# Weights of a recommendation tower in four transfers of 32 partitions, one in flight at a time, in place of one of 128

## Chip, cores and metric

The kernel runs on all 8 cores of one Trainium2 chip. Each core takes 256 of the 2048 samples and the cores exchange nothing. The metric is the device time in microseconds of the slowest core; smaller is better.

## What is computed

For each sample 26 rows of 128 values are looked up, one from each of 26 tables (`ids` says which). With the dense features `x` (128 values) they give the products of every pair:

```python
e = stack([tbl_f[ids[:, f]] for f in range(26)], axis=1)      # (2048, 26, 128)
sd = einsum('bfd,bd->bf', e, x)                               # 26 products with x
ss = einsum('bfd,bgd->bfg', e, e)                             # 26 x 26, the 325 pairs above the diagonal are used
h = concatenate([x, sd, pairs, x], axis=1)                    # 607 columns
h = maximum(h @ W_top1 + b_top1, 0)                           # 512
h = maximum(h @ W_top2 + b_top2, 0)                           # 256
y = h @ W_top3                                                # 1
```

All is float32.

## The kernel before

The 256 samples of a core are two halves (s = 0, 1) of 128. The work has three stages, which overlap.

**Look-up in small tables.** Ten of the tables (`ONE_HOT`) are loaded whole, 512 KB each, into `small_raw`, by SyncE (lines 294 and 296), with two in flight (`TABLES_AHEAD`): before table t it waits for table t - 2. VectorE and ScalarE make one-hot matrices and split the tables in a high and a low part (lines 370, 375, 421, 427), TensorE multiplies them (line 574), ScalarE copies the results into `ET` (line 445).

**Look-up by gather.** The other 16 tables stay in memory. GpSimd issues 32 indirect DMAs (line 333), each of 128 rows of 512 bytes, in order: sets (0, 0) to (0, 3) of the first half, then (1, 0) to (1, 3) of the second, four gathers a set. Between many of them it fills a dummy tile (`pause`, line 338), which paces it. Each set has one semaphore `rows_in[s][g]`. TensorE transposes a set in `turn(s, g)` (line 585) once its four gathers have landed, and ScalarE copies it into `ET` (line 451).

**Products and tower.** `grams(s, g)` (line 601) makes the products of 32 samples (16 matmul records in the trace); VectorE (line 381) and ScalarE (line 458) each copy two of their four blocks into `gram`, which lies over `small_raw`. When a half is complete, SyncE, and for the second half ScalarE too, carry strips of it by DMA into `z` (lines 310, 474). Then `layer_1_dense(s)` (line 608: W_top1's rows for `x`), `layer_1(s)` (line 616: the pairs, from `z`), `layer_2(s)` (line 626) and `layer_3(s)` (line 638); VectorE adds biases and cuts at zero (line 384), and ScalarE does the last of these (line 462) and writes `y` (line 466).

All weights and biases lie side by side in one tile `w_all` of 128 partitions and 4104 columns, 2052 KB, laid out on the host, and one DMA on SyncE loads it (line 300). It is issued after the wait of line 299, that is once the last gather of the first half has landed, so behind all ten tables. Since `x` is twice in the tower's input, VectorE first adds two blocks of W_top1 (line 403, `w1_dense` plus `w1_again`); this is the first use of the weights, and `layer_1_dense(0)` on TensorE waits for it (`w1_summed`).

Every engine takes its instructions in program order, and the program's order is written by hand. Around the change:

- SyncE: the ten tables, the weights, strips of half 0 (after all copies of half 0), strips of half 1, the output.
- VectorE: copies of sets (0, 0) to (0, 3), the wait for the weights (line 402), the sum (line 403), copies (1, 0) and (1, 1), `layer_1_out(0)`, copies (1, 2) and (1, 3), and so on.
- ScalarE: waits for the weights only ahead of `layer_2_out_last()`, near the end.
- TensorE, after the look-ups:

```python
            grams(0, 0)
            grams(0, 1)
            turn(1, 0)
            grams(0, 2)
            grams(0, 3)
            grams(1, 0)
            turn(1, 1)
            pe.wait_ge(w1_summed, 1)
            layer_1_dense(0)
            grams(1, 1)
            turn(1, 2)
            layer_1(0)
            grams(1, 2)
            turn(1, 3)
            layer_1_dense(1)
            grams(1, 3)
```

Of the kernel before, what the change touches and what calls it, by code (L numbers as in the profile page):

```python
# [7 lines left out]
P = 128  # L8
# [65 lines left out]
def strip_rows(c):  # L74

    at = 0
    for i0, n, j0, m in CHUNK_STRIPS[c]:
        yield at, i0, n, j0, m
        at += n * m
# [62 lines left out]
B1_AT = W3_AT + L2_BLOCKS  # L142
B2_AT = B1_AT + L1_BLOCKS
W_COLS = B2_AT + L2_BLOCKS


def lay_out_weights(w1, b1, w2, b2, w3):
# [7 lines left out]
def build(nc, x_t, ids, small, table, weights, out):  # L155
    with ExitStack() as ctx:
        def sb(name, shape, dt=F32):
            return ctx.enter_context(nc.sbuf_tensor(name, shape, dt))
# [4 lines left out]
        def sem(name):  # L163
            return ctx.enter_context(nc.semaphore(name))
# [20 lines left out]
        z = sb("z", [P, PAIR_CHUNKS, B])  # L185
        w_all = sb("w_all", [P, W_COLS])
        w1_pairs = w_all[:, W_PAIRS_AT:W_DENSE_AT].rearrange("p (c n) -> p c n", c=PAIR_CHUNKS)
# [4 lines left out]
        b1_sb = w_all[:, B1_AT:B2_AT]  # L192
        b2_sb = w_all[:, B2_AT:W_COLS]
        h1 = sb("h1", [P, L1_BLOCKS, B])
# [18 lines left out]
        first_in = [sem(f"first_in{h}") for h in range(2)]  # L213
        rows_in = [[sem(f"rows_in{s}_{g}") for g in range(GRAMS)] for s in range(SUBS)]
        starts_added = sem("starts_added")
        w_in = sem("w_in")
        zero_col_done = sem("zero_col_done")
        zeroed = sem("zeroed")
        minus_first_done = sem("minus_first_done")
# [34 lines left out]
        def gram_block(s, g, r):  # L254

            slot = (GRAMS * s + g) % GRAM_SLOTS * PER
            at = s * P + r * QUADS + g * PER
            return (gram[0:COLS, :, at:at + PER],
                    ps_gram[r * FPAD:r * FPAD + COLS, slot:slot + PER, r * COLS:(r + 1) * COLS].rearrange("i q j -> i j q"))


        def layer_1_bank(s, m):
            return ps_acc[:, s, m * P:(m + 1) * P]

        def layer_2_bank(s, m):
            return ps_turn[:, m, 0, :] if s == 0 else ps_gram[:, m * GROUP, :]
# [4 lines left out]
        def spread_of(t):  # L271

            return [t in ts for ts in SPREADS].index(True)
# [9 lines left out]
        @block.sync  # L283
        def _(sp):
            sp.dma_start(ids_sb[:, :], ids).then_inc(ids_in, 16)
            for t in range(OH):
                if t >= TABLES_AHEAD:

                    sp.wait_ge(small_in[t - TABLES_AHEAD] if t > TABLES_AHEAD else first_in[1], 16)
                if t == 0:  # L290

                    for h in range(2):
                        half = slice(h * HALF * D, (h + 1) * HALF * D)
                        sp.dma_start(small_raw[:, t, half], small[t, :, half]).then_inc(first_in[h], 16)
                    continue
                sp.dma_start(small_raw[:, t, :], small[t, :, :]).then_inc(small_in[t], 16)
                if t == 1:
                    sp.dma_start(x_sb[:, :], x_t).then_inc(x_in, 16)
            sp.wait_ge(rows_in[0][GRAMS - 1], 16 * SET_GATHERS)
            sp.dma_start(w_all[:, :], weights).then_inc(w_in, 16)  # L300
            for s in range(SUBS):

                sp.wait_ge(gram_out_act, 2 * GRAMS * (s + 1))
                sp.wait_ge(gram_out_dve, 2 * GRAMS * (s + 1))
                b = slice(s * P, (s + 1) * P)
                for c in range(PAIR_CHUNKS):
                    if s == 1 and c in BY_ACT:
                        continue
                    for at, i0, n, j0, m in strip_rows(c):
                        sp.dma_start(z[at:at + n * m, c, b], gram[i0:i0 + n, j0 - 1:j0 - 1 + m, b]).then_inc(z_in[s][c], 16)  # L310

            sp.wait_ge(y_done, 1)
            sp.dma_start(out.rearrange("b o -> o b"), y[:, :]).then_inc(y_out, 16)
            sp.wait_ge(y_out, 16)
# [26 lines left out]
        @block.vector  # L341
        def _(dve):
            dve.wait_ge(consts, 3)
            dve.tensor_copy(ident_h[:, :], ident[:, :]).then_inc(ident_h_done, 1)
            dve.tensor_copy(minus_first[:, :], minus_first_i[:, :]).then_inc(minus_first_done, 1)
            dve.tensor_copy(minus_chunk[:, :], minus_chunk_i[:, :]).then_inc(minus_chunk_done, 1)

            dve.wait_ge(ids_in, 16)
            dve.tensor_copy(ids_h[:, :, :].rearrange("p s t -> p (s t)"), ids_sb[:, 2 * GATHERS:]).then_inc(ids_cast, 1)

            def one_hots_first():

                dve.wait_ge(ids_spread, 1)
                dve.wait_ge(minus_first_done, 1)
                dve.tensor_scalar(ids_off[:, 0, :], id_banks[0][:, 0:B], minus_first[:, 0:1], None,
                                  ALU.add).then_inc(ids_off_first, 1)
                dve.wait_ge(ids_off_first, 1)
                for c in range(CHUNKS):
                    dve.tensor_scalar(one_hot_first[:, c, :], ids_off[:, 0, :], float(c), None,  # L359
                                      ALU.is_equal).then_inc(one_hot_first_done, 1)  # L360

            def one_hots(k):
                t = BY_VECTOR[k][0]

                dve.wait_ge(ids_off_done, spread_of(t))
                if k >= PAIR_SLOTS:

                    dve.wait_ge(looked_up, BY_VECTOR[k - PAIR_SLOTS][1] + 1)
                for c in range(CHUNKS):
                    dve.tensor_scalar(one_hot_vector[:, k % PAIR_SLOTS, :, c, :], ids_off[:, t:t + 2, :], float(c), None,  # L370
                                      ALU.is_equal).then_inc(one_hot_vector_done, 1)

            def low_part(t):
                dve.wait_ge(part_hi, t)
                dve.tensor_tensor(parts[:, (t - 1) % PART_SLOTS, 1, :], small_raw[:, t, :],  # L375
                                  parts[:, (t - 1) % PART_SLOTS, 0, :], ALU.subtract).then_inc(part_lo, 1)

            def gram_out(s, g):
                dve.wait_ge(gram_done, GRAMS * s + g + 1)
                for r in (0, 1):  # L380
                    dve.tensor_copy(*gram_block(s, g, r)).then_inc(gram_out_dve, 1)  # L381

            def biased_relu(to, source, bias):
                return dve.tensor_scalar(to, source, bias, 0.0, ALU.add, ALU.max)  # L384

            def layer_1_out(s):
                dve.wait_ge(layer_1_done, s + 1)
                for m in range(L1_BLOCKS):
                    biased_relu(h1[:, m, s * P:(s + 1) * P], layer_1_bank(s, m), b1_sb[:, m:m + 1]).then_inc(h1_out, 1)

            def layer_2_out(s, m):
                dve.wait_ge(layer_2_done, L2_BLOCKS * s + m + 1)
                biased_relu(h2[:, m, s * P:(s + 1) * P], layer_2_bank(s, m), b2_sb[:, m:m + 1]).then_inc(h2_out_dve, 1)

            one_hots_first()
            for k, pair in enumerate(BY_VECTOR):
                one_hots(k)
                for t in pair + (BY_SCALAR,) * (pair[1] == BY_SCALAR - 1):
                    low_part(t)
            for g in range(GRAMS):  # L400
                gram_out(0, g)
            dve.wait_ge(w_in, 16)
            dve.tensor_tensor(w1_dense[:, :], w1_dense[:, :], w1_again[:, :], ALU.add).then_inc(w1_summed, 1)
            gram_out(1, 0)
            gram_out(1, 1)
            layer_1_out(0)
            gram_out(1, 2)
            gram_out(1, 3)
            layer_2_out(0, 0)
            layer_2_out(0, 1)  # L410
            layer_1_out(1)
            layer_2_out(1, 1)

        @block.scalar
        def _(act):
# [44 lines left out]
            def layer_2_out_last():  # L460
                act.wait_ge(layer_2_done, L2_BLOCKS + 1)
                act.activation(h2[:, 0, P:2 * P], layer_2_bank(1, 0), ACT.Relu, bias=b2_sb[:, 0:1]).then_inc(h2_out_act, 1)  # L462
# [6 lines left out]
            def strips_out():  # L469
                act.wait_ge(gram_out_act, 2 * GRAMS * SUBS)  # L470
                act.wait_ge(gram_out_dve, 2 * GRAMS * SUBS)
                for c in BY_ACT:
                    for at, i0, n, j0, m in strip_rows(c):
                        act.dma_start(z[at:at + n * m, c, P:2 * P],
                                      gram[i0:i0 + n, j0 - 1:j0 - 1 + m, P:2 * P]).then_inc(z_in[1][c], 16)
# [52 lines left out]
            turned_out(1, 3)  # L528
            gram_out(1, 3)
            strips_out()  # L530
            act.wait_ge(w_in, 16)
            layer_2_out_last()
            layer_3_out()

# [189 lines left out]
```

## Time and profile before

| what | us |
|---|---|
| median of 3 runs | 79.81 |
| lowest and highest | 79.05, 80.78 |
| the profiled run's own time | 79.03 |
| its span on the slowest core (core 2) | 77.2 |
| spans of the other cores | 73.9 to 76.0 |
| busy on core 2: TensorE, GpSimd, ScalarE, VectorE | 62.6, 44.6, 39.0, 37.0 |

The span runs from a core's first to its last instruction in one profiled execution. The profiled run's own time is that of the same execution, measured as the others are; what lies between it and the span is start and end of the program. Times inside the span count from its start.

### The profile page before, as it was taken

The numbers are of one execution on the slowest core, as the hardware profiler recorded it, in microseconds if no ns is written. First come the engines' busy times: TensorE is split into PE (matmuls) and PEld (weight loads), VectorE is DVE, ScalarE is ACT, GpSimd is POOL, SyncE is SP. The second block draws the span as 40 slices with busy tenths as digits, with TensorE's granted clock in tenths as the row PEclk, the third lists the DMA queues.
The fourth block names the chain that finished last, engine by engine and source line by source line (L and its number), as shares of the span: only waits on it lengthen the run. The fifth ranks groups of instructions, "written<-read, shape, count | busy, mean of one in ns | idle before, by whom it ended". The sixth has DMA issues, their size and how long they took to land.

```text
span 77.2 us, 1245 instructions; the slowest of 8 cores (73.9 to 77.2 us)
## 1 busy us (share of the span) xinstructions
PE 62.6 (81%) x471; PEld 57.4 (74%) x471; DVE 37.0 (48%) x82; ACT 39.0 (51%) x63; POOL 44.6 (58%) x64
## 2 busy tenths in 40 slices
PE   5929997668999988597791399997999979679790
PEld 4718896548979877596790399996999969279650
DVE  1299948997299799980033003360304405200510
ACT  6888549990799979955133053344530533000011
POOL 4477888888887888888878887888500000000000
PEclk9999999995599999999999965999999999999999
DMA  0979799788797784298996111225310000330000
GB/s 9 171 180 348 254 216 267 250 244 216 183 250 157 195 297 127 59 238 272 285 300 174 45 34 34 66 57 99 77 34 0 0 0 0 46 74 0 0 8 1
DMA packets 4085, 10.17 MB, mean 132 GB/s; under 512 B 997, under 2 KB 2030, under 8 KB 3950
## 3 DMA queue, kind: packets, MB, share of 16 engines
q1 hardware_dynamic: 2790, 7.87, 34.8%
q0 software_dynamic: 1024, 2.10, 13.4%
q10 hardware_dynamic: 264, 0.11, 1.0%
q8 instruction: 4, 0.07, 0.3%
q14 instruction: 3, 0.02, 0.1%
HBM read 9.62 MB, written 0.00 MB: 125 GB/s over the span
## 4 chain that ended last, share of the span: by engine, by line
POOL 36%; PE 30%; DMA 16%; issue 8%; ACT 5%; DVE 2%; SPq 0%
POOL rows L333 30%; PE ps_gram L601 16%; DMA rows<-table,ids_at 10%; PE ps_acc L616 10%; POOL pause L338 5%; DMA z<-small_raw 3%; PE ps_gram L626 3%; ACT ET L451 3%; DMA ids_sb<-ids 2%; ACT small_raw L458 2%; PE ps_turn L585 1%; DVE small_raw L381 1%; DVE h L384 1%; PE ps_gram L638 1%; ACT y L466 0%
## 5 line engine op out<-in xcount | busy, mean ns | idle before, releaser
L333 POOL DMA_INDIRECT rows<-table,ids_at x32 | 35.5, 1108 | 9.0 <-POOL pause L338 6.0
L574 PE MATMUL ps_acc<-one_hot_vector,parts 128*128 128x256 f32 x128 | 19.0, 305 | 2.2 <-DVE parts L375 0.7
L574 PEld LDWEIGHTS ps_acc<-one_hot_vector,parts 128*128 128x128 f32 x128 | 17.3, 208 | 3.2 <-ACT ET L445 1.6
L601 PE MATMUL ps_gram<-ET 128*122 128x104 f32 x128 | 16.3, 289 | 1.9 <-ACT ET L451 1.0
L601 PEld LDWEIGHTS ps_gram<-ET 128*122 128x122 f32 x128 | 15.7, 205 | 2.5 <-ACT ET L451 1.4
L381 DVE COPY small_raw<-ps_gram 26x208 f32<-26x208 f32 x16 | 5.8, 363 | 19.9 <-PE ps_gram L601 19.7
L370 DVE TENSOR_SCALAR one_hot_vector<-ids_off 128x512 fp32r<-128x512 f16 x32 | 14.2, 513 | 0.0
L458 ACT ACTIVATE small_raw<-ps_gram 26x208 f32<-26x208 f32 x16 | 5.4, 338 | 15.7 <-PE ps_gram L601 15.5
L375 DVE TENSOR_TENSOR parts<-small_raw,parts 128x1024 fp32r<-128x1024 f32 x9 | 10.8, 1217 | 4.2 <-ACT parts L421 4.2
L421 ACT ACTIVATE parts<-small_raw 128x1024 fp32r<-128x1024 f32 x9 | 9.6, 1061 | 5.1 <-DMA small_raw<-small 5.1
L451 ACT ACTIVATE ET<-ps_turn 128x512 f32<-128x512 f32 x8 | 8.8, 1096 | 3.0 <-PE ps_turn L585 2.9
L585 PE MATMUL ps_turn<-ident,rows 128*128 128x128 f32 x32 | 4.9, 275 | 4.4 <-DMA rows<-table,ids_at 4.4
L616 PE MATMUL ps_acc<-z,w_all 128*128 128x128 f32 (+2 forms) x64 | 7.6, 276 | 1.0 <-DMA z<-small_raw 1.0
L616 PEld LDWEIGHTS ps_acc<-z,w_all 128*128 128x128 f32 (+2 forms) x64 | 7.3, 192 | 1.2 <-DMA z<-small_raw 1.2
L338 POOL MEMSET pause<- 128x256 f32 x22 | 8.0, 364 | 0.0
L585 PEld LDWEIGHTS ps_turn<-ident,rows 128*128 128x128 f32 x32 | 3.6, 142 | 4.9 <-issue 3.6
L445 ACT ACTIVATE ET<-ps_acc 128x256 f32<-128x256 f32 x10 | 6.3, 626 | 1.7 <-PE ps_acc L574 1.7
L384 DVE TENSOR_SCALAR h<-ps_acc,w_all 128x128 f32<-128x128 f32 x8 | 2.3, 345 | 8.5 <-PE ps_acc L616 8.5
L551 PE MATMUL ps_acc<-one_hot_first,small_raw 128*128 128x256 f32 x16 | 3.7, 386 | 1.4 <-DVE one_hot_first L359 1.4
L462 ACT ACTIVATE h<-ps_gram,w_all 128x128 f32<-128x128 f32 x1 | 0.4, 367 | 8.5 <-PE ps_gram L626 8.5
L551 PEld LDWEIGHTS ps_acc<-one_hot_first,small_raw 128*128 128x128 f32 x16 | 3.0, 190 | 2.0 <-DMA small_raw<-small 1.6
L427 ACT ACTIVATE one_hot_scalar<-ids_off,minus_chunk 128x256 fp32r<-128x256 f16 x8 | 3.4, 494 | 0.0
(42 smaller groups left out, 41.3 us busy)
## 6 DMA issues: line engine op xcount, KB each, us to landing
small_raw<-small SPq DMA_DIRECT2D x9, 512.0 KB, 5.7
w_all<-weights SPq DMA_DIRECT2D x1, 2052.0 KB, 10.8
small_raw<-small SPq DMA_DIRECT2D x2, 256.0 KB, 4.6
rows<-table,ids_at POOLq DMA_INDIRECT x32, 4.6
z<-small_raw SPq DMA_DIRECT2D x3, 64.0 KB, 2.6
x_sb<-x_t SPq DMA_DIRECT2D x1, 128.0 KB, 5.7
z<-small_raw SPq DMA_DIRECT2D x2, 50.0 KB
z<-small_raw ACTq DMA_DIRECT2D x1, 64.0 KB, 3.4
```

Source lines behind the costliest of these rows:

```text
L333: pool.indirect_dma_start(out=rows[:, GRAMS * s + g, k, :], out_offset=None, in_=table, in_offset=bass.IndirectOffsetOnAxis(ap=ids_at[:, n ...
L338: pool.memset(pause[:, :], 0.0).then_inc(paused, 1)
L370: dve.tensor_scalar(one_hot_vector[:, k % PAIR_SLOTS, :, c, :], ids_off[:, t:t + 2, :], float(c), None, ALU.is_equal).then_inc(one_hot_vec ...
L375: dve.tensor_tensor(parts[:, (t - 1) % PART_SLOTS, 1, :], small_raw[:, t, :], parts[:, (t - 1) % PART_SLOTS, 0, :], ALU.subtract).then_inc ...
L421: act.activation(parts[:, (t - 1) % PART_SLOTS, 0, :], small_raw[:, t, :], ACT.Copy).then_inc(part_hi, 1)
L451: act.activation(ET[:, s, g * PER:(g + 1) * PER, :, 1 + OH:FEATURES].rearrange("d q r f -> d f r q"), ps_turn[:, n % TURN_SLOTS, :, :].rea ...
L458: act.activation(*gram_block(s, g, r), ACT.Copy).then_inc(gram_out_act, 1)
L551: last = pe.matmul(ps_acc[:, 0, 0:B], small_raw[:, 0, c * D:(c + 1) * D], one_hot_first[:, c, :], start=(c == 0), stop=(c == CHUNKS - 1))
L574: last = pe.matmul(ps_acc[:, t % 2, 0:B], parts[:, (t - 1) % PART_SLOTS, part, c * D:(c + 1) * D], one_hot, start=(c + part == 0), stop=(p ...
L585: last = pe.transpose(ps_turn[:, n % TURN_SLOTS, k, :], rows[:, n, k, :], ident[:, :])
L601: last = pe.matmul(ps_gram[0:GRAM_ROWS, n % GRAM_SLOTS * PER + q, 0:QUAD * COLS], rows_used, quad[:, :, 1:FEATURES], start=True, stop=True)
L616: last = pe.matmul(layer_1_bank(s, m), w1_pairs[0:k, c, m * P:(m + 1) * P], z[0:k, c, s * P:(s + 1) * P], start=False, stop=(c == PAIR_CHU ...
```

## The change

The load of `w_all` is cut by partitions into four: partitions 0 to 31, 32 to 63, 64 to 95 and 96 to 127, each with all 4104 columns (513 KB). SyncE issues them in this order and waits for each to land before it issues the next. Each has a semaphore of its own, and VectorE and ScalarE wait for all four where they waited for one. Nothing else changes.

```diff
+W_LOADS = 4
...
-        w_in = sem("w_in")
+        w_in = [sem(f"w_in{n}") for n in range(W_LOADS)]
...
             sp.wait_ge(rows_in[0][GRAMS - 1], 16 * SET_GATHERS)
-            sp.dma_start(w_all[:, :], weights).then_inc(w_in, 16)
+            for n in range(W_LOADS):
+                if n:
+
+                    sp.wait_ge(w_in[n - 1], 16)
+                part = slice(n * P // W_LOADS, (n + 1) * P // W_LOADS)
+                sp.dma_start(w_all[part, :], weights[part, :]).then_inc(w_in[n], 16)
...
-            dve.wait_ge(w_in, 16)
+            for loaded in w_in:
+                dve.wait_ge(loaded, 16)
             dve.tensor_tensor(w1_dense[:, :], w1_dense[:, :], w1_again[:, :], ALU.add).then_inc(w1_summed, 1)
...
             strips_out()
-            act.wait_ge(w_in, 16)
+            for loaded in w_in:
+                act.wait_ge(loaded, 16)
             layer_2_out_last()
```

## Rows read from the trace of the kernel before

**Rows 1.** The page's head

```profile
span 77.2 us, 1245 instructions; the slowest of 8 cores (73.9 to 77.2 us)
```

**Rows 2.** The list of cores

```profile
core 0: 74.4 us, clock 1.000
...
core 2: 77.2 us, clock 0.956
core 3: 74.7 us, clock 0.977
```

**Rows 3.** The chain that ended last, core 2 (start us, us, what)

```profile
35.92 7.67 DMA rows<-table,ids_at
```

**Rows 4.** Timeline of core 2 (start us, us, engine line op; in brackets idle before)

```profile
31.67 0.33 SPq L300 DMA_DIRECT2D w_all<-weights  x1
...
43.73 0.63 PE L585 MATMUL ps_turn<-ident,rows 128*128 128x128 f32 x4 [2.96 <-DMA rows<-table,ids_at]
...
44.20 6.92 PE L601 MATMUL ps_gram<-ET 128*122 128x104 f32 x48
...
49.44 0.76 DVE L381 COPY small_raw<-ps_gram 26x208 f32<-26x208 f32 x2 [1.71 <-PE ps_gram L601]
...
50.13 0.67 DVE L403 TENSOR_TENSOR w_all<-w_all 128x512 f32<-128x512 f32 x1
...
51.38 1.06 PE L608 MATMUL ps_acc<-x_sb,w_all 128*128 128x128 f32 x8
```

**Rows 5.** Gathers of the stretch 30 to 37 us, core 2

```profile
DMA to landing us min/median/max: 2.8/7.9/8.9
```

**Rows 6.** Gathers of the stretch 40 to 50 us, core 2

```profile
DMA to landing us min/median/max: 2.5/2.5/3.6
```

**Rows 7.** DMA issues of core 2 (count, KB each, median us to landing)

```profile
small_raw<-small SPq DMA_DIRECT2D x9, 512.0 KB, 5.7
w_all<-weights SPq DMA_DIRECT2D x1, 2052.0 KB, 10.8
...
rows<-table,ids_at POOLq DMA_INDIRECT x32, 4.6
...
ids_sb<-ids SPq DMA_DIRECT2D x1, 42.0 KB, 1.9
```

**Rows 8.** DMA issues of the stretch 6 to 6.5 us, core 2

```profile
small_raw<-small SPq DMA_DIRECT2D x1, 512.0 KB, 4.4
```

**Rows 9.** Timeline of core 0, 31 to 52 us

```profile
31.79 0.33 SPq L300 DMA_DIRECT2D w_all<-weights  x1
...
42.47 0.63 PE L585 MATMUL ps_turn<-ident,rows 128*128 128x128 f32 x4 [1.58 <-DMA rows<-table,ids_at]
...
42.94 5.27 PE L601 MATMUL ps_gram<-ET 128*122 128x104 f32 x48
...
48.48 1.06 PE L608 MATMUL ps_acc<-x_sb,w_all 128*128 128x128 f32 x8
```

**Rows 10.** The chain that ended last, core 3

```profile
55.41 2.53 DMA rows<-table,ids_at
...
58.08 0.64 PE ps_turn L585 x4
```

**Rows 11.** A stretch of core 2: busy us of each engine, granted clock, DMA share

```profile
43.70:47.00 3.30, 3.27 (x22) 3.30 (x23) 0.02 (x1) 1.07 (x2) 2.76 (x5) 0.69 0.19 52
```

**Rows 12.** Core 1: its weights, then its timeline

```profile
w_all<-weights SPq DMA_DIRECT2D x1, 2052.0 KB, 8.0
...
51.40 1.09 PE L585 MATMUL ps_turn<-ident,rows 128*128 128x128 f32 x4 [1.94 <-DMA rows<-table,ids_at]
...
52.28 4.92 PE L616 MATMUL ps_acc<-z,w_all 128*128 128x128 f32 x32
```

**Rows 13.** Timeline of core 5

```profile
43.32 0.63 PE L585 MATMUL ps_turn<-ident,rows 128*128 128x128 f32 x4 [2.63 <-DMA rows<-table,ids_at]
...
43.78 5.26 PE L601 MATMUL ps_gram<-ET 128*122 128x104 f32 x48
```

## The prediction

> **What bounds the kernel now.** I read the page's head and the list of cores first. The slowest core (core 2) spans 77.2 us and the others 73.9 to 76.0 [rows 1, 2]; the profiled run took 79.03 us, so 1.83 us lie around the span, and I keep them. Then the chain that ended last on core 2 [rows 3]: one of its links is a gather of table rows that is issued at 35.92 and lands only 7.67 us later, and the turn of those rows and the Gram matmuls come behind it. The timeline of the same stretch [rows 4] shows what lies beside it. The weights (2052 KB) are issued at 31.67 in one transfer. Turn (1, 0) starts at 43.73, after 2.96 us in which TensorE idles: its Gram matmuls of sets (0, 0) and (0, 1) were done at 40.77. The gathers of that stretch take 2.8, 7.9 and 8.9 us (least, median, most) [rows 5]; once the weights are in, at 31.67 + 10.8 = 42.47 [rows 7], they take 2.5 in the median [rows 6]. So a gather issued while the whole of the weights is queued lands close to the weights' own end. The weights themselves are not late: VectorE takes them up at 50.13, 7.7 us after they landed, and TensorE at 51.38 [rows 4]. The transfer costs time through the gathers, not through its own data.
>
> The wait also cost clock. After the idle of 2.96 us core 2's granted clock was 0.69 in 43.7 to 47.0 (a mean of stretches at 2.4 and at 1.2 GHz) [rows 11], and its 48 Gram matmuls took 6.92 us, where core 0's, after an idle of 1.58, took 5.27 [rows 4, 9]: 1.65 us. Core 1 idled 1.94 and was slowed as well (its 32 matmuls of layer 1 took 4.92); core 5 idled 2.63 and was not (5.26 for the 48) [rows 12, 13]. So an idle of two to three microseconds is followed by the lower level on some cores and not on others.
>
> **What the change removes.** At most 513 KB of weights are queued at a time in place of 2052. The tables (512 KB each, two in flight) take 5.7 us in the median, and the 32 gathers, half of them issued beside tables, 4.6 [rows 7]; with one 513 KB piece in flight I give a gather those 4.6 us. Bounds: 2.5, as with an empty queue, and 8.9, as now [rows 5, 6]. The last gather of set (1, 0) then lands on core 2 at 35.92 + 4.6 = 40.5, just before TensorE asks for it at 40.77, and the 2.96 us of idle and up to 1.65 us of clock go. On core 0 the 1.58 us go: turn (1, 0) starts at 42.47 - 1.58 = 40.89 [rows 9]. GpSimd issues gathers by itself and waits for no weights: its pace stays.
>
> **What it adds.** Three more transfers on SyncE at 0.33 us each [rows 4]; nothing else is due on that queue until the strips of the first half, behind DVE's last copy of set (0, 3) at 49.44 + 0.76. They cost nothing, unless the last piece is issued later than that; with 4.4 us a piece it is issued at 45. ScalarE's four waits stand ahead of layer 2's last output, twenty microseconds later: nothing. VectorE's four waits count, for the last piece is what it waits for. Behind them on VectorE stand the sum of two weight blocks (0.67 us), the copies of Gram blocks (1, 0) and (1, 1) and layer 1's output; TensorE stands behind the sum with `layer_1_dense(0)` and, its queue being in order, with all that follows.
>
> So the price of a piece decides. Rows around it:
> - Low end: the ids, 42 KB in 1.9 us, give the part that does not grow with bytes [rows 7]. Core 1's weights took 8.0 us [rows 12]: (8.0 - 1.9) / 2010 KB x 513 KB = 1.6, so a piece takes 1.9 + 1.6 = 3.5.
> - Core 2's weights took 10.8 [rows 7]: in the same way 1.9 + 2.3 = 4.2.
> - One table of 512 KB on core 2, issued at 6.42 with its forerunner nearly in: 4.4 [rows 8].
> - High end: the tables' median, 5.7, with another 512 KB beside them.
>
> I take 4.4, the row of equal size and nearly alone. Four make 17.6 (14.0 to 22.8). Core 0 issues the weights at 31.79, the latest row I have: 31.79 + 17.6 = 49.39 for the last landing, in place of 31.79 + 10.8. Then VectorE's sum of 0.67 and two hand-overs of 0.04: `layer_1_dense(0)` starts at 50.1. TensorE is ready for it at 40.89 + (48.48 - 42.47) = 46.9, so it idles 3.2 us here: the wait for gathers has been exchanged for a wait for weights. From that matmul to the end core 0 has 74.4 - 48.48 = 25.92 us [rows 2, 9], which gives a span of 76.0. To this comes the clock behind the new idle: between 0 and 1.65 us, and as two of the three idles above were followed by a drop, 1.1. Span 77.1, time 77.1 + 1.83 = 78.9.
>
> On core 2 the same sum gives 31.67 + 17.6 + 0.74 = 50.0 against 51.38 now: 1.4 us earlier, then the clock's share back. On core 0 it is 1.6 later. The slowest core gains a little and the quick ones lose; since the time is that of the slowest, it hardly moves.
>
> The profiled run (79.03) is the low end of the runs before (median 79.81). Part of what made the others longer will be late gathers, which go; I add 0.3 for what stays: **79.2 us**, 0.8% under the median.
>
> A rule bears on the piece's rate. The rows show no transfer that writes only 32 partitions: every load here fills 128. The Trainium skill (SBUF — State Buffer, Door 1: The DMA port swizzle) says that 32 neighbouring partitions reach 8 of the 16 write ports, with about 218 GB/s in place of 436, and puts about 2 us of fixed time on every transfer. An estimate by that page is 2.0 + 2.4 = 4.4 us a piece, by which the sum above stands; with all 16 ports it would be 3.2 us, the weights would be in at 44.6 and the new wait would be gone. The rule speaks against rival A.
>
> **Rivals.**
> A, the pieces are quick (4.0 us or less). The last lands at 31.79 + 16.0 = 47.8, the dense matmul starts at 48.5, at core 0's present time, and its span is 74.4. The gathers that come last then set the end: core 3's is issued at 55.41, lands 2.53 later and is followed by 16.6 us (58.08 to 74.7) [rows 2, 10]. Span 74.7, time 76.5, with the 0.3 76.8. For it: core 1's rate gives 3.5. Against: core 2's gives 4.2, and the only load of this size with little beside it took 4.4. 27%.
>
> B, the pieces are slow, and the kernel gets slower. A piece writes a quarter of the partitions, and if only half of the write paths serve it, it moves at half the rate: from core 1's rate 1.9 + 2 x 1.6 = 5.1, from core 2's 1.9 + 2 x 2.3 = 6.5. At 5.7, between them and also the tables' median, four take 22.8: landing at 54.6, dense at 55.3, span 55.3 + 25.9 + 1.65 = 82.9, time 85.0 with the 0.3. It decides from 4.9 us a piece on, where the sum passes 81.4. Against: the eight cores load with gaps now, so each should find the memory freer. 20%.
>
> C, the gathers stay late: their 7.9 us come from all cores' reading at once, not from what is queued on this core. The turn on core 2 stays at 43.73, the weights (49.3) hide under 50.13, and the time is 79.03 + 0.3 = 79.3. For it: the cores load their weights at the same time (core 0's are issued at 31.79, core 2's at 31.67), so the trace can't part the one from the other. Against: on core 2 the gathers are back at 2.5 as soon as its own transfer is in. 12%.
> The Trainium skill (DMA: Bandwidth & Descriptors, Queues, rings and completion order) says that a DMA engine takes turns between its queues packet by packet; by that a gather would hardly suffer from the length of the other queue, before or after, and the result would be rival C's. The 7.9 us against 2.5 don't look like it.
>
> **How the numbers follow.** Forecast (pieces of 4.1 to 4.9 us, new wait in place of the old) 41%, A 27%, B 20%, C 12%. The forecast's own range is 77.0 to 81.3. About 2% of 79.81 can be told from no change: below 78.2 or above 81.4. Faster: nine tenths of A, a fifth of the forecast, a little of C: 0.34. Slower: nine tenths of B, a tenth of the forecast: 0.22. The same: 0.44. The range takes in A (76.8, and 76.4 with a little less than the 0.3) and B up to 5.2 us a piece, 83.0.
>
> **What would show it.** In the new profile: four issues of 513 KB on SyncE, each 4.4 us from issue to landing, 17 to 18 us from first to last; turn (1, 0) without a wait on cores 0 and 2; gathers of 31 to 45 us landing in 3 to 5; VectorE idle 2 to 3 us before its sum of weight blocks, released by a transfer, and TensorE idle 2 to 4 us before `layer_1_dense(0)`, with a dropped clock behind it on some cores. The prediction is wrong if the pieces take under 4.1 or over 4.9 us, if turn (1, 0) still waits for its rows, or if a wait appears that is not named here.

## The result, and the profile after

The change makes the kernel slower: 83.62 us in the median of 4 runs (83.02 to 84.94) against 80.3 (79.05 to 81.37, now four runs) before, a ratio of 1.050 with a 95% interval of 1.032 to 1.068. Some executions of any kernel take some per cent longer than the rest, mostly with the cores of one die at a lower clock, and ratios here leave them out (means of 83.4 against 79.4), so they are not quotients of the medians. The prediction was 79.2 us with a range of 76.4 to 83.0: both the value and the range were missed. The profiled run took 83.02 us, its slowest core (now core 0) spans 81.2, and the rest ends at 77.9 to 80.7; before, it was 73.9 to 77.2 [rows 1, 2]. No core is left at 74 us: the loss is on all eight.

The chain that ended last on core 0, in order of time (start us, us, what):

```profile
31.37 5.35 DMA w_all<-weights
36.72 0.02 issue
36.74 0.32 SPq L306
...
47.22 5.21 DMA w_all<-weights
52.42 0.03 issue
...
52.55 0.70 DVE w_all L410
53.25 0.04 issue
53.29 2.08 PE ps_acc L616 x8
55.37 3.27 PE ps_gram L609 x16
```

Core 2's chain before ran through a gather [rows 3]. This one runs through the four pieces of weights, one behind the other, from 31.37 to 52.42: 21.05 us, where core 2's single transfer took 10.8 [rows 7]. The timeline of core 0 (in brackets the idle time before an instruction) shows who waits for them:

```profile
31.37 16.15 SPq L306 DMA_DIRECT2D w_all<-weights  x4
...
42.30 0.63 PE L593 MATMUL ps_turn<-ident,rows 128*128 128x128 f32 x4 [1.56 <-DMA rows<-table,ids_at]
...
47.87 0.60 PE L593 MATMUL ps_turn<-ident,rows 128*128 128x128 f32 x4
...
52.55 0.69 DVE L410 TENSOR_TENSOR w_all<-w_all 128x512 f32<-128x512 f32 x1 [5.42 <-DMA w_all<-weights]
...
53.29 2.08 PE L616 MATMUL ps_acc<-x_sb,w_all 128*128 128x128 f32 x8 [4.82 <-DVE w_all L410]
```

TensorE is ready for `layer_1_dense(0)` at 47.87 + 0.60 = 48.47 and starts it at 53.29 (before, on this core, at 48.48 [rows 9]). Turn (1, 0) waits 1.56 us for its gathers, as long as before (1.58). And the eight matmuls take 2.08 us in place of 1.06. The stretches of core 0 (busy us of the engines, then granted clock, DMA share, GB/s) tell why:

```profile
48.00:53.20 5.20, 0.47 (x5) 0.23 (x3) 0.65 (x1) 1.70 (x3) 4.11 (x8) 0.91 0.84 183
53.20:55.20 2.00, 1.91 (x9) 1.91 (x10) 0.77 (x3) 0.00 (x0) 1.73 (x3) 0.50 0.26 66
...
57.00:59.00 2.00, 2.00 (x11) 2.00 (x11) 0.32 (x1) 0.32 (x1) 0.00 (x0) 0.50 0.03 8
```

The granted clock is 0.50 (1.2 GHz) from the end of the idle to 59 us. From the dense matmul to the end core 0 now takes 81.2 - 53.29 = 27.9 us, where it took 25.9.

What was hoped of the gathers came in part. On core 4, gathers of 30 to 37 us, then of 38 to 48 us, both while pieces are in flight:

```profile
DMA to landing us min/median/max: 3.1/4.3/5.4
...
DMA to landing us min/median/max: 2.8/4.2/5.5
```

No gather of this core takes 8 us as on core 2 before [rows 5], but those of the second stretch take 4.2 where core 2's took 2.5 with the weights in [rows 6]. Turn (1, 0) waits 0.8 us in the mean of the eight cores, before 1.2.

### The profile page after: what moved, and what is told of

Its sections match the earlier page's. It is cut to its first block, busy times and chain, and to the rows that moved or that the text cites. A ratio compares the mean times of both kernels' runs of the same rounds, so it can differ in the third digit from the quotient of the medians.

```text
span 81.2 us, 1251 instructions; the slowest of 8 cores (77.9 to 81.2 us)
## 1 busy us (share of the span) xinstructions
PE 63.5 (78%) x471; PEld 58.3 (72%) x471; DVE 37.1 (46%) x82; ACT 39.2 (48%) x63; POOL 44.4 (55%) x64
## 4 chain that ended last, share of the span: by engine, by line
DMA 42%; PE 24%; issue 23%; DVE 3%; SPq 3%; ACT 3%; DVEq 0%
DMA small_raw<-small 26%; DMA w_all<-weights 13%; PE ps_acc L624 9%; PE ps_gram L609 9%; DMA z<-small_raw 3%; PE ps_gram L634 3%; PE ps_acc L616 3%; ACT ET L458 1%; DVE small_raw L387 1%; DVE h L390 1%; PE ps_turn L593 1%; DVE w_all L410 1%; ACT small_raw L465 1%; SPq L297 1%; SPq L306 1%
## 5 line engine op out<-in xcount | busy, mean ns | idle before, releaser
L387 DVE COPY small_raw<-ps_gram 26x208 f32<-26x208 f32 x16 | 5.8, 364 | 17.9 <-PE ps_gram L609 17.6
L616 PE MATMUL ps_acc<-x_sb,w_all 128*128 128x128 f32 x16 | 3.1, 358 | 4.8 <-DVE w_all L410 4.8
L616 PEld LDWEIGHTS ps_acc<-x_sb,w_all 128*128 128x128 f32 x16 | 2.8, 260 | 5.1 <-DVE w_all L410 5.1
```

What stands on the lines that cost most here:

```text
L616: pe.matmul(layer_1_bank(s, m), w1_dense[:, m * P:(m + 1) * P], x_sb[:, s * P:(s + 1) * P], start=(m == 0), stop=False)
```

## The experiments

"Us a piece" below is the time from the first to the last issue of weights on SyncE, divided by the pieces between them, and of that the median of eight cores in the profiled run. For the change it is 5.17. The experiments ran in three sessions on three chips, each beside runs of the kernel before; "beside" gives their median. In many of these runs one of the cores 0 to 3 ended 2 to 6 us after the rest, so spans core by core say more here than the slowest alone.

**Cut by columns** (`e1_cols`): the same bytes, count and waits, but every piece on all partitions.

```diff
-                part = slice(n * P // W_LOADS, (n + 1) * P // W_LOADS)
-                sp.dma_start(w_all[part, :], weights[part, :]).then_inc(w_in[n], 16)
+                part = slice(n * W_COLS // W_LOADS, (n + 1) * W_COLS // W_LOADS)
+                sp.dma_start(w_all[:, part], weights[:, part]).then_inc(w_in[n], 16)
```

> The same four transfers of 513 KB, one in flight, but cut by columns (1026 of the 4104 on all 128 partitions). Theory 1 (a piece on 32 neighbouring partitions is written at about half the rate of one on 128): a piece takes 3.8 to 4.5 us instead of 5.1, the last lands 15.5 to 18 us after the first issue instead of 21, and the time is 78.5 to 80.5 us. Theory 2 (a piece of 513 KB costs what it costs, by its fixed part and by what the eight cores read at the same time, however it is cut): 5.0 to 5.3 us a piece, 20.5 to 21.5 us in all, 83 to 84 us.

Four pieces on core 5, from its chain:

```profile
31.16 3.94 DMA w_all<-weights
35.11 3.98 DMA w_all<-weights
39.11 4.01 DMA w_all<-weights
43.14 4.03 DMA w_all<-weights
```

4.04 us a piece, and 16.0 us in all on this core. Seven cores end at 72.9 to 75.6, as quick as before or quicker, though VectorE still waits 1.3 to 3.2 us for the last piece on each of them; core 3 ends at 79.6. The time is 81.06 us beside 80.3, a ratio of 1.017 (0.998 to 1.036), which shows no clear difference. Theory 1 holds for the pieces; its time was too low, because of core 3, on which more below.

**Every fourth partition** (`e2_stride`): 32 rows of full length again, but spread.

```diff
-                part = slice(n * P // W_LOADS, (n + 1) * P // W_LOADS)
+                part = slice(n, P, W_LOADS)
```

> Four transfers of 32 partitions each, one in flight, as in the change, but each takes every fourth partition (n, n + 4, n + 8 and so on) in place of 32 neighbouring ones. Rows of equal length, equal bytes, equal count of rows. Theory 1 (the place of the partitions decides the rate): 3.8 to 4.5 us a piece and 78.5 to 80.5 us, as with the cut by columns. Theory 2 (bytes and sharing decide): 5.0 to 5.3 a piece, 83 to 84 us. A third case, that 32 long rows of 16 KB are slow wherever they lie: 5.0 to 5.3 here, but not with the cut by columns.

Core 5's first two pieces:

```profile
31.03 4.18 DMA w_all<-weights
35.22 4.09 DMA w_all<-weights
```

4.13 us a piece, so neither the length nor the count of rows makes the change's pieces slow. Six cores span 73.8 to 76.2, cores 1 and 3 78.7 and 78.9; the median time is 81.53 us beside 80.3, again above what theory 1 gave.

**Source or target** (`e9_spread_source`, `e10_spread_target`). The stride moved the rows both in memory and on the chip, so each was moved alone. The array of weights is laid out anew for it, which costs the kernel nothing.

```diff
-                sp.dma_start(w_all[part, :], weights[part, :]).then_inc(w_in[n], 16)
+                sp.dma_start(w_all[part, :], weights[n:P:W_LOADS, :]).then_inc(w_in[n], 16)
```

```diff
-                sp.dma_start(w_all[part, :], weights[part, :]).then_inc(w_in[n], 16)
+                sp.dma_start(w_all[n:P:W_LOADS, :], weights[part, :]).then_inc(w_in[n], 16)
```

> Each piece goes to 32 neighbouring partitions, as in the change, but its rows lie apart in memory (every fourth row of an array that is laid out for it). Theory 1a (where a piece is written decides): 5.0 to 5.4 us a piece, 15.5 to 16.5 us from the first issue to the fourth. Theory 1b (the change reads 513 KB that lie together in memory, and that is what is slow): 3.9 to 4.3 a piece, 12 to 13 us.

> Each piece goes to every fourth partition, but its rows lie together in memory, 513 KB in one stretch. Theory 1a (where it is written): 3.9 to 4.3 us a piece, 12 to 13 us from the first issue to the fourth. Theory 1b (where it is read): 5.0 to 5.4 and 15.5 to 16.5.

SyncE's queue on core 5 (first issue, us until the last one's end), with neighbouring partitions and spread rows in memory:

```profile
31.97 16.29 SPq L306 DMA_DIRECT2D w_all<-weights  x4
```

and with spread partitions and neighbouring rows in memory:

```profile
31.80 12.72 SPq L306 DMA_DIRECT2D w_all<-weights  x4
```

5.14 and 4.26 us a piece over the eight cores: where a piece is written decides, where it is read hardly matters. The single times are 84.0 and 83.56 us beside 81.16; in the second core 1 alone ended at 81.8 and the other seven at 73.9 to 78.6, in the first all lie between 78.4 and 82.2.

**Spread, but in one half** (`e11_spread_in_half`).

```diff
-                part = slice(n * P // W_LOADS, (n + 1) * P // W_LOADS)
+                part = slice(n // 2 * P // 2 + n % 2, (n // 2 + 1) * P // 2, 2)
```

> Each piece goes to 32 partitions of one half: 0, 2 to 62, then 1, 3 to 63, then 64, 66 to 126 and 65 to 127. If a half of the partitions is served by half of the write paths, however the rows lie in it: 5.0 to 5.4 us a piece, as in the change. If it is rows close together that collide: 4.0 to 4.6 us.

```profile
32.22 18.14 SPq L306 DMA_DIRECT2D w_all<-weights  x4
```

This is core 0. 5.62 us a piece and a single time of 85.92 us beside 81.16. Spreading within one half does not help, spreading over both does. That it is slower still than 32 neighbours neither case expected, and it stays unexplained. Pieces of two short blocks, one in each half, were not tried.

**What grows with bytes** (`e7_two_parts`, `e8_two_cols`): `W_LOADS = 2` in the change and in the cut by columns, so pieces of 1026 KB on 64 neighbouring or on all partitions.

> The change with two transfers of 64 neighbouring partitions (1026 KB each), one in flight. It measures what part of a piece's 5.1 us grows with bytes. If 64 neighbouring partitions are written no quicker than 32: 1.9 + 2 x 3.2 = 8.3 us a piece, 16.6 in all. If the rate rises with the number of partitions: 6 to 7 us a piece, 12 to 14 in all.

> Two transfers of 2052 columns on all 128 partitions (1026 KB each), one in flight. From 4.15 us for 513 KB in this cut and 1.9 us for what does not grow with bytes: 1.9 + 2 x 2.25 = 6.4 us a piece, 12.8 in all; the same in both theories of the place, and the measure for the two transfers by partitions.

DMA issues of core 5 with 64 neighbouring partitions (count, KB each, us to landing), then of core 0 with all:

```profile
w_all<-weights SPq DMA_DIRECT2D x2, 1026.0 KB, 8.6
```

```profile
w_all<-weights SPq DMA_DIRECT2D x2, 1026.0 KB, 5.2
```

The medians are 8.17 and 5.24 us. On three cores the second took 6.6 to 7.3, so its mean is 5.8; the other means are 8.3, and 5.14 and 4.06 for the pieces of 513 KB. Twice the bytes cost 8.17 - 5.17 = 3.0 us more on neighbouring partitions and 5.24 - 4.04 = 1.2 on all (3.1 and 1.7 by the means). So a piece of the change is about 2.2 us that don't depend on bytes and 3.0 that do, some 170 KB a us, and the same bytes over all partitions move 1.8 to 2.5 times as fast. The 8.3 expected of the first came; the 6.4 of the second was too much. The times are 80.08 us (one run) and 83.76 and 79.37, beside 81.31: too few for a verdict, but with two pieces even neighbouring partitions, 16.3 us in all, showed no loss.

**No waits between the pieces** (`e3_no_waits`).

```diff
-                if n:
-
-                    sp.wait_ge(w_in[n - 1], 16)
```

> The four transfers of 32 neighbouring partitions are issued one behind the other without a wait between them. Theory 1: a piece still moves at about half the rate, but the pieces overlap if they are served side by side; all landed after 11 to 16 us. Theory 2: the fixed part is paid once, 10.5 to 11.5 us as with the one transfer of before. Under both the weights are in before VectorE asks for them, the turn of set (1, 0) waits for its gathers as before (0 to 3 us), and the time is within 2% of before, 79.5 to 81.5 us.

On cores 4 to 7 the last piece landed 13.1 to 15.2 us after the first issue, as theory 1 had it. The time, which both theories put within 2% of before, was missed: 83.66 us, 1.050 (1.037 to 1.062), as slow as the change. Core 2, then the gathers of 31 to 38 us on core 5:

```profile
47.53 1.09 PE L590 MATMUL ps_turn<-ident,rows 128*128 128x128 f32 x4 [6.95 <-DMA rows<-table,ids_at]
48.41 6.68 PE L606 MATMUL ps_gram<-ET 128*122 128x104 f32 x48
```

```profile
DMA to landing us min/median/max: 5.8/10.8/11.8
```

With 2052 KB queued at the lower rate, the gathers behind them land later still: turn (1, 0) waits 5.7 us in the mean of the eight cores (2.6 to 7.0). I had priced the queue by its bytes and not by the time that it takes to empty. So the waits are not what makes the change slow; without them the loss only moves from the weights to the gathers.

**TensorE kept busy** (`e4_filled`).

```diff
+FILLERS = 36
...
+            for _ in range(FILLERS):
+                pe.matmul(ps_acc[:, 1, 0:B], *ones, start=True, stop=True)
             pe.wait_ge(w1_summed, 1)
             layer_1_dense(0)
```

> The change, and on TensorE 36 matmuls that nothing reads (128x256, bf16) ahead of its wait for the sum of the weight blocks, about 3.9 us of the 4.1 to 7.5 us that it idles there. If the lower clock behind that idle is the second part of the loss: the dense matmuls of layer 1 take 1.06 us in place of 2.08 and the 16 Gram matmuls 1.95 in place of up to 3.48, the span falls by 1.5 to 2.5 us and the time is 81.3 to 82.3 us. If the clock costs nothing beyond the wait: 83 to 84 us.

Core 3, its timeline and a stretch of it:

```profile
47.23 4.20 PE L679 MATMUL ps_acc<-const-bfloat16-1.0 128*128 128x256 bf16 x36
...
52.70 1.16 PE L617 MATMUL ps_acc<-x_sb,w_all 128*128 128x128 f32 x8 [1.27 <-issue]
```

```profile
52.70:55.00 2.30, 2.30 (x21) 2.30 (x22) 0.70 (x2) 0.00 (x0) 1.76 (x4) 1.00 0.26 61
```

The granted clock stays at 1.00 (2.4 GHz) here, and the eight matmuls take 1.05 to 1.16 us on every core; from the first of them to the end it takes 25.7 to 26.5 us, in the mean 26.1, where the change takes 26.3 to 27.9, in the mean 27.1. So the lower clock costs 0.9 us a core in the mean, and up to 2.0 (core 0, 27.9 where it took 25.9 before). The time is 83.34 us, 1.044 (1.025 to 1.062), and not the 81.3 to 82.3 expected: on cores 0, 2 and 4 the fillers ended 0.7 to 1.2 us after the weights' sum, and in the profiled run core 2, whose look-up ended 3 us late, was last. What the clock costs is read from the cores of two single executions; that it would come back in the time is not shown.

**In the order of use, and all at once** (`e5_by_need`, `e6_by_need_at_once`, `e12_by_need_again`).

```diff
+W_CUTS = [(W_DENSE_AT, W2_AT), (W_PAIRS_AT, W_PAIRS_AT + 2 * H1), (W_PAIRS_AT + 2 * H1, W_DENSE_AT), (W2_AT, W_COLS)]
...
-                part = slice(n * P // W_LOADS, (n + 1) * P // W_LOADS)
-                sp.dma_start(w_all[part, :], weights[part, :]).then_inc(w_in[n], 16)
+                part = slice(*W_CUTS[n])
+                sp.dma_start(w_all[:, part], weights[:, part]).then_inc(w_in[n], 16)
...
-            for loaded in w_in:
-                dve.wait_ge(loaded, 16)
+            dve.wait_ge(w_in[0], 16)
...
+            dve.wait_ge(w_in[3], 16)
             layer_1_out(0)
...
+            pe.wait_ge(w_in[1], 16)
+            pe.wait_ge(w_in[2], 16)
             layer_1(0)
...
+            pe.wait_ge(w_in[3], 16)
             layer_2(0)
```

ScalarE too waits for the fourth piece alone. `e6` leaves out SyncE's waits as well.

> Four transfers by columns on all 128 partitions, one in flight, in the order of use: first the two blocks that VectorE adds (512 KB), then the pairs' weights in two, then W_top2 with the biases. VectorE waits for the first alone before its sum, TensorE for the second and third before layer 1 of the pairs, both for the fourth before they use it. Theory (the loss is the wait for the last piece, and the short queue is a gain): the first piece lands some 4.2 us after issue, no engine waits for weights any more, the dense matmul starts at 46.5 to 48.5 us, spans are 73 to 75.5 us, and the time is 76.5 to 78.5 us, faster than before by 2 to 4%. Rival (the gathers or something else holds the cores whatever the weights do): 79.5 to 81 us.

> As the kernel whose four column transfers come in the order of use, but all four are issued at once, without a wait between them. Theory (a gather waits behind what this core has queued for its weights): the queue is as long as before the change, the gathers issued just after the weights take 7 to 9 us again, turn (1, 0) idles 1 to 3 us on most cores, and the time is that of before, 79.5 to 81 us. Rival (the gathers are late because all cores read at once, whatever is queued): no difference from the kernel with one in flight.

The gathers of 31 to 38 us on core 4, one piece in flight, then all four at once:

```profile
DMA to landing us min/median/max: 3.8/4.0/4.4
```

```profile
DMA to landing us min/median/max: 4.9/6.3/9.2
```

Turn (1, 0) waits 0.6 us in the mean of the cores in the one and 2.5 in the other. The eight cores read at once in both, but with all four queued they also read faster, so these two alone would leave room for rival C. `e3` closes it: its last pieces landed 11.8 to 13.9 us after their issue on cores 4 to 7, in `e6` 10.5 to 12.8 and on each of these cores sooner. So less was read in a us, and yet its gathers of 31 to 38 us took 9.3 to 10.8 in the median of each of these cores, in `e6` 6.3 to 7.7 and in `e5` 4.0 to 4.8. A gather waits behind what its own core has queued, and for as long as that takes to empty.

With one in flight no engine waits for weights. But ahead of turn (1, 2) TensorE now waits 0.7 to 1.9 us for gathers on four cores (0, 2, 5 and 6), where before it did on cores 1 and 7 alone (1.9 and 0.6); that takes back part of the gain. Spans by core are 74.6, 79.3, 73.9, 76.3, 74.2, 74.4, 75.4 and 75.5, and six of them are where the theory put them. The time is 81.31 us beside 81.31 all the same, since core 1 ended last in each of the four runs, at 79.3 to 80.0. With all at once it is 81.96 beside 81.31, so the times don't part the two kernels; the traces do. Of core 1 with one in flight, timeline and chain:

```profile
51.52 0.70 ACT L466 ACTIVATE small_raw<-ps_gram 26x208 f32<-26x208 f32 x2 [1.84 <-remote]
```

```profile
49.67 1.82 another core or an unknown queue
```

The Gram matmuls of set (1, 0) were over before turn (1, 1) at 48.47, and ScalarE and VectorE, which wait for them alone, both start at 51.52.

> The kernel with column transfers in the order of use once more, with more rounds. If what held core 1 at 79.3 to 80.0 us while six cores ended at 73 to 77 belongs to that chip: time 76.5 to 79.5 us, faster than before by 1 to 4%. If it belongs to the program: core 1 or core 3 again ends last at 78 to 80, and the time is within 1.5% of before.

80.14 us beside 81.16, a ratio of 0.982 with an interval of 0.949 to 1.015. On this other chip too core 1 or core 3 ended last in all six runs, while the others ended at 72 to 78. So the delay does not belong to one chip. Nor is it wholly new: in the 25 runs of the kernel before that were taken beside the experiments, core 1 or 3 ended last in 12. This version is not shown to be faster than the kernel before; no loss is shown either.

## Why the prediction was wrong

- What bounds the kernel: right. The gathers were late behind the core's own weights (`e5` against `e6` and `e3`), and the weights' data were wanted long after they had landed.
- Gathers at 4.6 us: about right (medians of 3.7 to 4.6 on cores 4 to 7), with single ones up to 5.9. But turn (1, 0) on core 0 was to start without a wait and waits 1.56 us; it needs the last of four gathers, not a median one. This missed gain does not reach the end, since the weights come later.
- Rival C is refuted by `e3` with `e6`.
- **The step that failed is the price of a piece**, "I take 4.4, the row of equal size and nearly alone". That row's transfer wrote 128 partitions, and the change's write 32. On core 0 four pieces took 21.05 us, 5.26 each, in place of 17.6. With `e1`, `e2`, `e9`, `e10` and `e11` the cause is shown: a piece that is written to one half of the partitions takes 5.14 to 5.62 us, one that is written to both 4.04 to 4.26, and by `e7` and `e8` what grows with bytes moves at about half the rate. That is rival B's mechanism, which had 20%; its bounds of 5.1 to 6.5 took the measured price in, and the 5.7 that it was worked out with was above what came. B's line with 5.26 a piece passes the end of the range, 83.0.
- The rule of the Trainium skill (SBUF — State Buffer, Door 1: The DMA port swizzle) named this mechanism: neighbouring partitions of one half reach 8 of 16 ports. `e9` and `e10` agree with it, and so does `e11` in being slow, though not in being slower than the change. But the estimate by it, 2.4 us for the bytes of a piece, came out at the number that I had already; measured are 3.0. A rule that says "half the rate" and a row of a full-width transfer cannot both give 4.4: had I doubled the byte part of that row, (4.4 - 1.9) x 2 + 1.9 = 6.9, the price would have stood above B's and the forecast on the slower side, this time too high (measured 5.17).
- By the rule of the Trainium skill on turns between queues (DMA: Bandwidth & Descriptors, Queues, rings and completion order) the prediction had a gather hardly suffer from the length of the other queue. That did not come: on core 4 gathers took 6.3 us in the median behind four pieces and 4.0 behind one.
- The sum on core 0 stands otherwise. Issue at 31.37 in place of 31.79 (-0.4), pieces 21.05 in place of 17.6 (+3.45), hand-overs to the dense matmul 0.87 in place of 0.74 (+0.1), the end behind it 27.9 in place of 25.92 + 1.1 (+0.9): 77.1 + 4.1 = 81.2, the span measured. Five sixths of the miss is the piece. Nearly all the rest is the clock, whose bounds (0 to 1.65) were too narrow as well: the idle was 4.8 us and not 3.2, and the end took 2.0 more than before. That the sum comes out on core 0 says little of the other cores: the prediction had core 2 gain 1.4 us up to its dense matmul, and it lost 0.7 (52.10 against 51.38).

## What to carry to other kernels

Cut a load by columns, or by partitions spread over both halves, rather than into blocks of neighbouring ones; here that alone is 4.1 against 5.2 us for 513 KB. A short queue does let gathers through, but every piece adds 2 to 3 us that don't depend on its bytes, so wait for each piece only where it is used. Price an unseen transfer from a row of its own shape. Where there is none, double the byte part of the nearest rows as a bound: here that gives 5.1 to 6.9, and 5.2 came.

## What the runs showed of the hardware that was not expected

- 32 partitions spread over one half were slower than 32 neighbours: 5.62 against 5.17 us for the same 513 KB, in one profiled run each.
- In most traces with one piece in flight ScalarE or VectorE started up to 4 us after the Gram matmuls that they wait for were over, between 45 and 57 us, and the trace names no releaser of this core. It was core 1 or 3, and in `e10` also core 0. In the cut by columns core 3 ended last in all four runs (77.9 to 80.8 us, the others mostly under 76), in the two kernels in the order of use with one in flight core 1 or 3 in all ten. The profiled runs of the kernel before, of `e3` (no waits) and of `e4` show no such wait in this stretch, nor does `e6` (no waits). In `e5` it takes back what the short queue gives: seven cores end by 76.3 us and core 1 at 79.3. Its cause is open; no experiment was made on it.
- In the change six cores idled 4.3 to 7.5 us ahead of the dense matmuls, and all six then took 2.07 or 2.08 us for the eight of them in place of 1.06. On core 0 the lower level lasted from 53.2 to 59 us, through work that kept TensorE busy. A seventh, core 6, idled 4.1 us and still did the eight in 1.16, but its granted clock was 0.50 a microsecond later (52.4 to 55.6 us).
